# Three buffers instead of two for the low halves of the probabilities ahead of their DMA transposes

## What was changed

`PL` gets a third buffer, at the end of its region of SBUF, which grows by 768 words in each partition. The transposes of the low halves count on three semaphores instead of two, picked by the tile's number modulo 3, and `transposes` takes the number of buffers. VectorE waits, before it writes the low half of tile m, for the transpose of tile m-3 instead of m-2. TensorE and GpSimd wait for three semaphores where they waited for two. `PH` keeps its two buffers.

```diff
-def transposes(m, parity):
+def transposes(m, buffer, buffers):
 
-    return sum(len(ring_parts(t)) for t in range(parity, m + 1, 2))
+    return sum(len(ring_parts(t)) for t in range(buffer, m + 1, buffers))
...
-        ra = sb("ra", [P, 23704], F32)
+        ra = sb("ra", [P, 23704 + SKP // 2], F32)
...
         PH = cut([2, SKP], F16, 2)
-        PL = cut([2, SKP], F16, 2)
+        PL = cut([3, SKP], F16, 2)
...
-        hT_dma, lT_dma = ([sem(f"{n}{k}") for k in range(2)] for n in ("hT_dma", "lT_dma"))
+        hT_dma, lT_dma = [sem(f"hT_dma{k}") for k in range(2)], [sem(f"lT_dma{k}") for k in range(3)]
...
                     sp.dma_start_transpose(PT[:, 1, :, at:at + end - first],
-                                           PL[first:end, m % 2, :]).then_inc(lT_dma[m % 2], 16)
+                                           PL[first:end, m % 3, :]).then_inc(lT_dma[m % 3], 16)
...
                     for p in range(2):
-                        pe.wait_ge(hT_dma[p], 16 * transposes(m, p))
-                    for p in range(2):
-                        pe.wait_ge(lT_dma[p], 16 * transposes(m, p))
+                        pe.wait_ge(hT_dma[p], 16 * transposes(m, p, 2))
+                    for p in range(3):
+                        pe.wait_ge(lT_dma[p], 16 * transposes(m, p, 3))
...
                 if m >= 2:
-                    act.wait_ge(hT_dma[m % 2], 16 * transposes(m - 2, m % 2))
+                    act.wait_ge(hT_dma[m % 2], 16 * transposes(m - 2, m % 2, 2))
                     act.wait_ge(p_low, m - 1)
...
                 dve.wait_ge(p_high, m + 1)
-                if m >= 2:
-                    dve.wait_ge(lT_dma[m % 2], 16 * transposes(m - 2, m % 2))
-                nc.vector.scalar_tensor_tensor(PL[:, m % 2, 0:SK], sc[:, m % 3, :], rr[:, m % 3:m % 3 + 1],
+                if m >= 3:
+                    dve.wait_ge(lT_dma[m % 3], 16 * transposes(m - 3, m % 3, 3))
+                nc.vector.scalar_tensor_tensor(PL[:, m % 3, 0:SK], sc[:, m % 3, :], rr[:, m % 3:m % 3 + 1],
                                                PH[:, m % 2, 0:SK], ALU.mult, ALU.subtract).then_inc(p_low, 1)
```

More of the change, by code:

```diff
@@ L526, in _ @@
             for p in range(2):
-                pool.wait_ge(hT_dma[p], 16 * transposes(TILES - 1, p))
-                pool.wait_ge(lT_dma[p], 16 * transposes(TILES - 1, p))
+                pool.wait_ge(hT_dma[p], 16 * transposes(TILES - 1, p, 2))
+            for p in range(3):
+                pool.wait_ge(lT_dma[p], 16 * transposes(TILES - 1, p, 3))
             pool.wait_ge(ln_out, 2 * NT - 1)
```

## The computation

```python
q = (x @ Wq)                      # 8 batches, 56 rows, 16 heads of 128
k = repeat(ctx @ Wk, 2); v = repeat(ctx @ Wv, 2)
scores = einsum('bhtd,bhsd->bhts', q, k) / scale
scores = where(mask, scores, -inf)
attn = softmax(scores, axis=-1)   # 8 x 16 x 56 rows of 1500
out = einsum('bhts,bhsd->bhtd', attn, v)
x = layernorm(x + out.reshape(...) @ Wo)
```

## Baseline

| | |
|---|---|
| time, median of 3 runs (lowest to highest) | 495.73 us (494.87 to 496.96) |
| profiled execution: its own time, its span | 493.08 us, 491.4 us |
| TensorE (PE) busy, share of the span | 443.2 us, 90% |
| VectorE (DVE) busy | 356.4 us, 73% |
| ScalarE (ACT) busy | 281.2 us, 57% |
| GpSimd (POOL) busy | 78.5 us, 16% |
| mean DMA rate over the span | 169 GB/s |

### One profiled run, no edit

One profiled execution on the slowest core, in us unless ns is written; L12 is line 12 of the kernel. 1 busy time (PEld: TensorE's weight loads), 2 busy tenths in 40 slices (PEclk: granted clock), 3 DMA queues, 4 the chain that ended last, 5 costly groups with the idle time before them and its releaser, 6 DMA issues.

```text
span 491.4 us, 7697 instructions
## 1 busy us (share of the span) xinstructions
PE 443.2 (90%) x2816; PEld 243.3 (50%) x2816; DVE 356.4 (73%) x682; ACT 281.2 (57%) x380; POOL 78.5 (16%) x63
## 2 busy tenths in 40 slices
PE   7998997598879999799989799998977999999992
PEld 4697553244335554355544455545644455445431
DVE  4599568799877998998799888894665444444334
ACT  4555549769758769787398687583134232222331
POOL 6144000060050230500400500004220100000000
PEclk9999999799989999999999999999989999999997
DMA  8950006999998999999999999999899599992201
GB/s 251 363 135 4 0 1 119 218 191 205 167 207 155 207 192 200 204 194 175 188 194 205 209 168 185 146 161 191 215 302 247 122 213 228 232 236 44 44 0 39
DMA packets 234829, 83.03 MB, mean 169 GB/s; under 512 B 194536, under 2 KB 234280, under 8 KB 234536
## 3 DMA queue, kind: packets, MB, share of 16 engines
q1 hardware_dynamic: 234554, 82.31, 82.0%
q10 hardware_dynamic: 238, 0.23, 0.1%
HBM read 33.83 MB, written 0.46 MB: 70 GB/s over the span
## 4 chain that ended last, share of the span: by engine, by line
PE 58%; DVE 14%; DMA 7%; SPq 7%; ACT 5%; POOL 4%; issue 3%; DVEq 0%; ACTq 0%; POOLq 0%
PE ps L795 11%; DVE ra L1426 5%; PE ps L1001 5%; DMA ra<-ra 5%; PE ps L986 5%; PE ps L944 5%; DVE ra L1401 5%; PE ps L1012 4%; PE ps L739 4%; SPq L393 4%; PE ps L757 3%; PE ps L758 3%; PE ps L759 3%; PE ps L807 3%; SPq L399 3%
## 5 line engine op out<-in xcount | busy, mean ns | idle before, releaser
L795 PE MATMUL ps<-ra,c 128*128 128x448 f16 x576 | 118.8, 356 | 2.4 <-DMA ra<-ra 2.4
L1426 DVE SCALAR_TENSOR_TENSOR ra<-ra,rr 128x1500 f16<-128x1500 f32 x56 | 104.0, 1857 | 13.4 <-DMA ra<-ra 12.1
L1135 ACT ACTIVATE ra<-ra,nm 128x1500 f32<-128x1500 f32 x56 | 86.5, 1545 | 32.6 <-DVE nm L1401 32.5
L1401 DVE CUSTOM_DVE_ANT_0 ra<-ps,rb 128x1500 f32<-128x1500 f32 x56 | 96.3, 1720 | 8.8 <-PE ps L759 7.1
L1144 ACT ACTIVATE ra<-ra,rr 128x1500 f16<-128x1500 f32 x56 | 86.0, 1536 | 20.5 <-issue 15.6
L795 PEld LDWEIGHTS ps<-ra,c 128*128 128x128 f16 x576 | 55.9, 99 | 54.7 <-issue 4.2
L757 PE MATMUL ps<-rb,rc 128*128 128x500 f16 x168 | 64.2, 382 | 9.5 <-ACT rb L1115 7.5
L758 PE MATMUL ps<-rb,rc 128*128 128x500 f16 x168 | 64.0, 381 | 0.0
L759 PE MATMUL ps<-rb,rc 128*128 128x500 f16 x168 | 63.9, 380 | 0.0
L1605 DVE SCALAR_TENSOR_TENSOR rb<-ps,ra,rb 128x256 f16<-128x256 f32 x32 | 15.5, 484 | 47.1 <-ACT rb L1233 47.1
L1233 ACT ACTIVATE rb<-ps,ra 128x256 f16<-128x256 f32 x32 | 15.1, 473 | 45.8 <-PE ps L1012 45.7
(11 more groups left out here) (200 smaller groups left out, 567.6 us busy)
## 6 DMA issues: line engine op xcount, KB each, us to landing
ra<-in_L_ffn_w_gate SPq DMA_DIRECT2D x6, 768.0 KB, 5.0
ra<-in_L_ffn_w_up SPq DMA_DIRECT2D x6, 768.0 KB, 7.3
ra<-in_L_ffn_w_down SPq DMA_DIRECT2D x6, 768.0 KB, 9.9
rb<-in_ctx SPq DMA_DIRECT2D x16, 256.0 KB
ra<-in_L_xattn_Wq SPq DMA_DIRECT2D x1, 2048.0 KB, 11.0
ra<-in_L_xattn_Wo SPq DMA_DIRECT2D x1, 2048.0 KB, 18.2
ra<-ra SPq DMA_TRANSPOSE x126, 4.2
rb<-in_ctx SPq DMA_DIRECT2D x8, 192.0 KB
```

Of the source, the lines that this page charges most:

```text
L795: last = nc.tensor.matmul(o, c16[:, (g // 2) % 3, ch, t, :], PT[:, ph, t, cols], start=(t == 0 and ch == 0 and ph == 0), stop=(t == KT - 1 ...
L1135: nc.scalar.activation(sc[:, n % 3, :], sc[:, n % 3, :], ACT.Exp, bias=nm[:, n % 3:n % 3 + 1], scale=-1.0, accum_out=rs[:, n % 3:n % 3 + 1 ...
L1401: nc.vector.tensor_tensor_reduce(out=sc[:, n % 3, :].rearrange("p (k s) -> p k s", s=KB), in0=ps[:, NB * (n % 2):NB * (n % 2 + 1), 0:KB], ...
L1426: nc.vector.scalar_tensor_tensor(PL[:, m % 2, 0:SK], sc[:, m % 3, :], rr[:, m % 3:m % 3 + 1], PH[:, m % 2, 0:SK], ALU.mult, ALU.subtract). ...
```

## Expected

Two limits lie close together, TensorE and the DMA queue with its transposes. A quarter of the 12.1 us wait (3.0 us) returns, less some 0.5 us: 495.7 - 2.5 = 493.2 us, range 488.5 to 496.5.

## Measured

New time over old: 1.0138, so slower.

The changed kernel took 503.05 us (median of 4 runs, 501.59 to 504.02), against 495.64 us before (494.87 to 496.96). The ratio is 1.0138, with a 95% interval of 1.0086 to 1.0191, so it is slower, by more than noise. Timed once more with six runs on another occasion it took 500.58 us beside 496.88 us of the kernel before: 1.0103 [1.0044, 1.0162]. Medians here are of all runs, while the ratios leave out any run more than 1.5% above the fastest of its kernel. The profiled execution took 501.59 us, its span is 499.9 us, 8.5 us more than before.

What follows compares the result with a forecast made beforehand.

Steps and rivals of the forecast that it cites:

- VectorE's wait of 12.1 us for the transpose goes away: Before VectorE's low-half subtraction: the wait for the transpose two tiles before, 12.1 us in 10 waits, is no longer needed.
- the longest wait: VectorE's 3.27 us wait before the low-half subtraction at 240.81 us; that subtraction could start about 4 us sooner.
- Semaphores and the third buffer are nearly free: In the changed kernel: added semaphore waits are short; semaphores and loads landing behind earlier transposes together cost some 0.5 us.
- In a burst the DMA side sets the pace: Around the longest wait, the queue issues transposes and loads almost without a gap, 234.34 to 243.20 us; only 0.6 us lost.
- ScalarE's next high half stays where it is: After the longest wait, ScalarE's next high half still starts at 241.93 us, after 3.75 us idle.
- A quarter of the wait, 3.0 us, comes back: Score tiles masked sooner fill TensorE's idle time (2.3 us in 230:260, 3.7 us in 260:290); 3.0 of 12.1 us returns.
- Nothing else gets slower but for 0.5 us: Across the kernel, the only cost taken off the gain is some 0.5 us, for semaphores and loads behind earlier transposes.
- The strongest way to the slower side: Earlier transposes delay six later context loads on their queue, TensorE waits 0.5 us each: 498.7 us; over 0.5% slower, 0.08.

## Looking back

### Why the prediction was wrong

The forecast was 493.2 us with a range of 488.5 to 496.5; the kernel took 503.05 us, beyond the range and on the other side. The main cause: with the wait for transposes gone, VectorE runs earlier, and its low halves went ahead of GpSimd's subtraction, the last step before TensorE can use a new context, for contexts 3, 5 and 7. VectorE's low half and GpSimd's subtraction ran one after the other, not side by side. The subtraction took 4.4 to 4.6 us instead of 3.1, TensorE waited 12.8 us for it instead of 8.8, and its clock fell to 1.2 GHz around all three waits instead of one. Keeping just those three low halves behind the subtraction, with all else as changed, gave 494.92 us, the time of the kernel before (ratio 0.9996 [0.9945, 1.0047]). Lengthening GpSimd's split by 1.46 us for the same three contexts in the unchanged kernel gave 501.38 us. There the third context came some 3 us late, as a low half got ahead of the longer split too, and VectorE was held up longer as well; so this run shows that late contexts make such a loss, and not how much each 1.5 us costs.

Step by step:

- **VectorE's wait of 12.1 us for the transpose goes away.** Right: no such wait is left. But the low half behind the longest wait could not start 4 us sooner, as I read it: VectorE was busy until 237.54 us, so it was 3.3 us. And at that time it would have met the start of GpSimd's subtraction of context 6, at 237.62 us.
- **Semaphores and the third buffer are nearly free.** Right: with them and the old wait the kernel took 494.80 us, 1.0013 of before.
- **In a burst the DMA side sets the pace, and ScalarE's next high half stays where it is.** Right: after the longest old wait, ScalarE's high half came 3.9 us late at a moment when the kernel was 4.2 us late (245.88 for 241.93), so it moved by 0.3 us.
- **A quarter of the wait, 3.0 us, comes back, because TensorE gets scores sooner where it idles.** Too large, and in part the wrong place: of TensorE's idle 3.7 us in 260:290 before, 2.85 us were a wait for GpSimd's subtraction, where earlier scores do not help. Behind the longest old wait the masking of scores caught up by 2.7 us (from 4.4 us late to 1.7), but that lead was only in scores: the next context, which comes at the pace of the DMA queue, caught up by 0.7 us. By the starts of GpSimd's subtraction, 0.2 + 0.7 = 0.9 us came back between the losses. Nor is there a gain in the time once the loss is taken away: 494.92 us, beside 495.47 us of the kernel before.
- **Nothing else gets slower but for 0.5 us.** This is the step that failed. The forecast put at nothing what VectorE's earlier start does to GpSimd; it made three subtractions 1.3 to 1.5 us longer, TensorE's waits for them 4.0 us longer, and the kernel 3.7 to 7.4 us slower by the medians of its two measurements. I looked at what VectorE's wait does for VectorE, and not at which engine was at work while VectorE stood still. In the kernel before a low half that stretched to 3.19 us beside a GpSimd subtraction of 3.09 us, and a 128x1 instruction that took 3.02 us for 0.16, showed that the two hold each other up; the page of the profile showed TensorE waiting 8.8 us for that subtraction, which the trace divides into three waits. From these two together, the risk of three delays of up to 1.8 us (one low half) could have been worked out.
- **The strongest way to the slower side: TensorE waits longer for its next contexts, 498.7 us.** The place was right and the reason was not. I blamed the queue, where transposes would go ahead of loads; with almost all transposes as free as in the changed kernel, but the subtraction protected, no loss was left, and the first split that costs time started 0.3 us earlier than before. I also priced it without the clock. Ten dummy matmuls in front of each wait kept the clock full behind two of the three, and with the subtractions still at 4.4 to 4.6 us the time was 498.22 us, 2.4 to 4.8 us less than the changed kernel. The intervals of these times overlap, but in the traces the stretch from the cast of context 3 to the last masking is 6.4 us longer than before in the changed kernel and 2.2 us longer with the dummy matmuls.

The 8.5 us of the profiled execution, by how late the subtraction for each context starts (from 0.3 us early): +2.2 behind context 3, -0.2, +2.5 behind context 5, -0.7, +2.6 behind context 7 up to the last masking, and +2.4 in what follows, of which some part may be one more fall of the clock in the expert stage: the mean granted clock is 0.94 in 377:407 us, where it was 1.00 in 371:401 of the kernel before, and 6% of 30 us are 1.8 us. The same fall stands in the second trace of the changed kernel and in the one with dummy matmuls, and in none of the traces of the other kernels. Each of the three losses is 1.3 to 1.5 us of longer subtraction and about 1 us more. The total time at half clock is no measure of the loss by itself: with the old wait restored the trace shows 20.4 us of it ahead of the expert stage against 10.2 us in the kernel before, at a span of 492.0 for 491.4 us. My reading is that a spell costs time only where TensorE is the last to be ready; that, and why the last fall came, was not tried.

### What to carry to other kernels

Before a wait of VectorE is taken away, look at what GpSimd does in the same microseconds: if GpSimd reads SBUF and VectorE's instruction has two operands there, the wait may be what lets GpSimd go first. Here the GpSimd result that TensorE was waiting for was worth more than VectorE's head start: holding VectorE back for 12.9 us in three places took the loss away. Look for an instruction that takes many times its usual length (here 128x1 in 3.02 us for 0.16); here it marked such an exclusion in the trace of the kernel before. Where a transfer queue limits an engine's lead anyway, a deeper buffer may bring little (0.9 us here of 12.1 us of waits removed, and nothing that the times can show). One semaphore wait at the three places that collide undid the loss.

### What the runs showed of the hardware

The time that GpSimd's subtraction was held up stands in the trace as a longer instruction and not as a wait: 4.57 us for the usual 3.09, beside a low half of VectorE of 1.77 us that had begun 0.14 us earlier. VectorE's masking, with one operand in PSUM, ran at 1.72 us inside the same GpSimd subtraction. A lead of less than 0.1 us was enough to go first: with GpSimd's split made longer in the kernel before, the low half began at 276.23 us and the subtraction at 276.30 us, and the subtraction took 4.67 us. GpSimd's cast from float32 to float16 held VectorE up in the same way (2.86 and 2.74 us for 1.77).

TensorE's clock fell to half around waits of 4.73, 3.90 and 4.17 us, did not behind 2.61 and 2.85 us, and did behind 3.34 and 3.41 us; with the dummy matmuls ahead of the wait, it stayed full behind 2.58 and 1.95 us and fell behind 2.79 us. So the length of the wait alone does not decide it: it fell with 2.79 us and stayed with 2.85 us. The Trainium skill, page TensorE: Matmul & The Clock Gate, section "HAM oscillation — how this bites in real kernels", describes waits between bursts of matmuls after which each burst starts at the half rate. The trace of the changed kernel agrees for contexts 3 and 7, and not for context 5, where the first microsecond behind the wait ran at full clock (granted clock in the last column but two):

```profile
140.00:141.00 1.00, 0.56 (x6) 0.57 (x7) 0.95 (x2) 0.42 (x1) 0.92 (x2) 0.50 1.09 204
209.00:210.00 1.00, 0.55 (x9) 0.55 (x10) 0.94 (x2) 0.44 (x1) 0.92 (x2) 1.00 1.07 198
211.00:212.00 1.00, 1.00 (x4) 0.38 (x3) 1.00 (x1) 1.00 (x2) 0.00 (x0) 0.50 1.08 202
279.00:280.00 1.00, 0.65 (x7) 0.66 (x8) 0.94 (x2) 0.33 (x1) 0.92 (x2) 0.50 1.16 225
```
